# Mixture-of-experts stage on one core: twelve tiles sorted into blocks, four run densely through all experts

### What does this kernel compute?

```python
# T = 2048 tokens, d = 256, E = 16 experts, MOE_D = 176, K = 6
h = layernorm(x)
scores = softmax(h @ gate_w.T)
topk_w, topk_idx = top_k(scores, K)
cw = zeros((T, E)).at[arange(T)[:, None], topk_idx].add(topk_w)
for e in range(E):
    g = h @ w_gate[e].T
    u = h @ w_up[e].T
    y = y + cw[:, e:e + 1] * (silu(g) * u @ w_down[e].T)
out = x + y
```

### Which lines change?

Tiles 0 to 11 are sorted in one part into 87 blocks and all of them go to the DRAM sums. Tiles 12 to 15 are not sorted: each runs through all 16 experts, weighted with a share that is zero where the expert was not chosen, and its 16 products are summed in a PSUM bank of its own. The loop now runs over 151 items: 48 of tiles 12 to 14 (expert by expert), the 87 blocks, and 16 of tile 15. Three experts' weights are split on GpSimd ahead of the loop, and thirteen in three pieces each inside the first 42 steps, on ScalarE and VectorE. The table of A's rows and its gathers are gone. Of the merge, GpSimd adds three chunks and VectorE the fourth; all loads are issued from SyncE, the first chunk's into `h_rows`, the others into expert weights, after the fourth item of tile 15. Routing, the initial clearing and the index tables follow the new sizes.

```diff
-PARTS = ((0, 4), (4, NT))
-NPART = len(PARTS)
-BLOCKS = tuple((end - first) * TOPK + E - 1 for first, end in PARTS)
-FIRST_BLOCK = tuple(sum(BLOCKS[:q]) for q in range(NPART))
-TILES = sum(BLOCKS)
-NA, NB = BLOCKS
-TA = PARTS[0][1]
-TB = PARTS[1][1] - PARTS[1][0]
+TS = 12
+EARLY_DENSE = tuple(range(TS, NT - 1))
+LATE_DENSE = (NT - 1,)
+BLOCKS = TS * TOPK + E - 1
+ITEMS = ([(n, e) for e in range(E) for n in EARLY_DENSE] + [(None, t) for t in range(BLOCKS)]
+         + [(n, e) for e in range(E) for n in LATE_DENSE])
+FIRST = E * len(EARLY_DENSE)
+AFTER = FIRST + BLOCKS
+TOTAL = len(ITEMS)
...
-ON_POOL = 2
-EARLY = 12
-LATE_LOADS = (1, 4, 5, 9)
+ON_POOL = 3
+PIECES = ((0, GU), (GU, 2 * GU), (2 * GU, RAW))
 HIN = 7
 YBUF = 4
 SUMS = 3
-CHUNKS, CHUNK = 4, TB // 4
+CHUNKS, CHUNK = 4, TS // 4
 CHAIN = 15
...
+        dense_hi, dense_lo = ([t[:, n, :, :] for n in range(2)] for t in (hd_hi, hd_lo))
+        dense_hi, dense_lo = hT_hi + dense_hi, hT_lo + dense_lo
...
+        dense_rows = flat_w[:, (E - 1) * WS:(E - 1) * WS + (NT - TS) * D].rearrange("p (n d) -> p n d", d=D)
...
+        def piece_at(step):
+            count = step - len(EARLY_DENSE)
+            if 0 <= count < len(PIECES) * (E - ON_POOL):
+                return ON_POOL + count // len(PIECES), count % len(PIECES), count + 1
+            return None
+        def last_item(n):
+            return max(m for m, item in enumerate(ITEMS) if item[0] == n)
...
+                def dense_out(n):
+                    sp.wait_ge(s_dense, n - TS + 1)
+                    sp.dma_start(k.out_v[:, n, :], k.x[:, n, :]).then_inc(s_out, 16)
+                sp.dma_start(sum_rows(k, 0), k.x[:, 0:TS, :]).then_inc(k.x2_spilled, 16)
+                for e in range(RING, E):
                     split_done(sp, e - RING)
                     load_expert(sp, k, e)
...
+                for t in range(BLOCKS):
                     block_rows(t)
...
+                    if t - HIN - 2 in range(len(EARLY_DENSE)):
+                        dense_out(EARLY_DENSE[t - HIN - 2])
                 for a in range(SUMS):
-                    sp.wait_ge(s_acc[a], 16 * NB // SUMS)
-                for c in range(0, CHUNKS, 2):
+                    sp.wait_ge(s_acc[a], 16 * BLOCKS // SUMS)
+                for c in range(CHUNKS):
+                    if c == 1:
+                        sp.wait_ge(s_G2, AFTER + FIN_EXPERTS)
                     for a in range(SUMS):
                         sp.dma_start(fin(c, a), sum_rows(k, a)[:, CHUNK * c:CHUNK * (c + 1), :]).then_inc(s_fin[c], 16)
                 for c in range(CHUNKS):
...
+                    if c < CHUNKS - 1:
+                        sp.wait_ge(s_padd, 2 * c + 2)
+                    else:
+                        sp.wait_ge(s_add, 2)
+                    sp.dma_start(k.out_v[:, CHUNK * c:CHUNK * (c + 1), :], fin(c, 0)).then_inc(s_out, 16)
+                dense_out(NT - 1)
+                sp.wait_ge(s_out, 16 * (NT - TS + CHUNKS))
...
+                pool.wait_ge(s_slot, 1)
+                pool.wait_ge(s_row, TS)
+                for m in range(TS * TOPK):
+                    scatter(m)
                 pool.wait_ge(k.x2_spilled, 16)
...
+                for t in range(BLOCKS):
+                    add_rows(t)
+                for c in range(CHUNKS - 1):
+                    pool.wait_ge(s_fin[c], 16 * SUMS)
+                    for a in range(1, SUMS):
+                        nc.gpsimd.tensor_tensor(fin(c, 0), fin(c, 0), fin(c, a), ALU.add).then_inc(s_padd, 1)
+                        pool.wait_ge(s_padd, 2 * c + a)
...
+                offs = {}
+                def offset(m):
+                    n, e = ITEMS[m]
+                    if n is not None and m > 0 and ITEMS[m - 1][1] == e and ITEMS[m - 1][0] is not None:
+                        offs[m] = offs[m - 1]
+                        return
+                    at = e if n is None else BLOCKS + e
+                    offs[m] = pe.value_load(woff[0:1, at:at + 1], min_val=0, max_val=(E - 1) * WS)
+                def weights(m, col, count=D):
+                    return k.W[:, bass.ds(offs[m] + col, count)]
+                def front(m):
+                    n, e = ITEMS[m]
+                    if n is None:
+                        pe.wait_ge(s_lo, m - 2)
+                        h_hi, h_lo = hT_hi[m % 2], hT_lo[m % 2]
+                    else:
+                        h_hi, h_lo = dense_hi[n - TS], dense_lo[n - TS]
+                    if m < FIRST and n == EARLY_DENSE[0]:
+                        split_done(pe, e)
+                    if m >= 2:
+                        pe.wait_ge(s_a, m - 1)
+                    if m == 1:
+                        pe.wait_ge(s_ex, 2)
+                    out = psGU[m % 2]
                     for c in range(DC):
-                        hi = weights(off, OFF_HI + c * GU, GU)
-                        nc.tensor.matmul(out, hT_lo[t % 2][:, c, :], hi, start=(c == 0), stop=False)
-                        nc.tensor.matmul(out, hT_hi[t % 2][:, c, :], weights(off, OFF_LO + c * GU, GU),
+                        hi = weights(m, OFF_HI + c * GU, GU)
+                        nc.tensor.matmul(out, h_lo[:, c, :], hi, start=(c == 0), stop=False)
+                        nc.tensor.matmul(out, h_hi[:, c, :], weights(m, OFF_LO + c * GU, GU),
                                          start=False, stop=False)
-                        last = nc.tensor.matmul(out, hT_hi[t % 2][:, c, :], hi, start=False, stop=(c == DC - 1))
+                        last = nc.tensor.matmul(out, h_hi[:, c, :], hi, start=False, stop=(c == DC - 1))
                     last.then_inc(s_G1, 1)
...
+                def back(m):
+                    n, e = ITEMS[m]
+                    pe.wait_ge(s_lo, m + 1)
+                    if n is None:
+                        need(pe, s_y, e - 1)
+                        if e < 2:
+                            pe.wait_ge(s_dense, e + 1)
+                        out, first, final = psOut[e % 2], True, True
+                    else:
+                        out, first, final = psDense[n - TS], e == 0, e == E - 1
+                    buf = (m + 3) % 2
                     hi, lo = aT_hi[buf], aT_lo[buf]
...
+                    nc.tensor.matmul(out, lo[:, 0, :], weights(m, OFF_D0), start=first, stop=False)
+                    nc.tensor.matmul(out, hi[:, 0, :], weights(m, OFF_D0_LO), start=False, stop=False)
+                    nc.tensor.matmul(out, hi[:, 0, :], weights(m, OFF_D0), start=False, stop=False)
+                    nc.tensor.matmul(out, lo[:, 1, :], weights(m, OFF_D1), start=False, stop=False)
+                    nc.tensor.matmul(out, hi[:, 1, :], weights(m, OFF_D1), start=False, stop=final).then_inc(s_G2, 1)
+                pe.wait_ge(s_table, 1)
+                pe.wait_ge(s_dlo, 2)
                 offset(0)
...
+                for s in range(TOTAL + 2):
+                    if s < TOTAL:
+                        front(s)
+                    if s + 1 < TOTAL:
                         offset(s + 1)
-                    if s <= TILES:
-                        turned(s + 2)
+                    if 1 <= s <= TOTAL:
+                        turned(s - 1)
                     if s >= 2:
-                        back(s - 2, offs[s - 2])
+                        back(s - 2)
...
+                def piece_high(e, p):
+                    if p == 0:
+                        act.wait_ge(k.w_loaded[e % RING], 16 * (e // RING + 1))
+                    first, end = PIECES[p]
+                    nc.scalar.activation(k.W[:, e * WS + first:e * WS + end], k.stage[e % RING][:, first:end],
+                                         ACT.Copy).then_inc(s_whi, 1)
...
+                for n in range(NT):
                     row(n)
...
+                choice()
+                for i in range(TS // 2, NP):
+                    dense_low(i)
+                dense_choice()
...
+                def product(m):
+                    n, e = ITEMS[m]
+                    dve.wait_ge(s_sg, m + 1)
+                    if n is None:
+                        dve.wait_ge(s_share, e + 1)
+                        by = share[:, e % 4:e % 4 + 1]
+                    else:
+                        by = dense_share[:, n - TS, e:e + 1]
+                    if m >= 2:
+                        dve.wait_ge(s_T, m - 1)
+                    up, gate = psGU[m % 2], sg[m % 2]
+                    nc.vector.scalar_tensor_tensor(out=act_buf[:, m % 2, 0:P], in0=up[:, UP:GU], scalar=by,
                                                    in1=gate[:, 0:P], op0=ALU.mult, op1=ALU.mult)
...
+                def piece_low(e, p, count):
+                    stage, hi = k.stage[e % RING], k.W[:, e * WS:e * WS + RAW]
+                    low = k.W[:, e * WS + OFF_LO:(e + 1) * WS]
+                    first, end = PIECES[p]
+                    end = min(end, OFF_D1)
+                    dve.wait_ge(s_whi, ON_POOL + count)
```

(208 more changed lines are left out.)

353 lines of the change are left out of this document (105 added, 248 removed).

### Where does the old version spend its time?

One profiled execution on the slowest core, in us unless ns is written; L12 is line 12 of the kernel. 1 busy time (PEld: TensorE's weight loads), 2 busy tenths in 40 slices (PEclk: granted clock), 3 DMA queues, 4 the chain that ended last, 5 costly groups with the idle time before them and its releaser, 6 DMA issues.

```text
span 602.1 us, 13051 instructions
## 1 busy us (share of the span) xinstructions
PE 467.6 (78%) x3693; PEld 403.7 (67%) x3714; DVE 416.2 (69%) x1186; ACT 341.8 (57%) x737; POOL 421.6 (70%) x461
## 2 busy tenths in 40 slices
PE   3688999977878854741999992799999999999700
PEld 2467777753445543730999992799998889999600
DVE  5575877888999954876786761577767567767425
ACT  2486666554888963442676660567655566676400
POOL 4642958594887757677777776078888888888770
PEclk9898999998999985555799997799999999999955
DMA  9799996000000003685988763678888888997696
GB/s 320 319 294 326 328 327 204 2 1 1 2 2 1 1 0 127 190 288 175 346 288 256 246 206 109 186 134 148 149 150 140 148 142 143 156 147 121 71 313 236
DMA packets 71667, 101.49 MB, mean 169 GB/s; under 512 B 6960, under 2 KB 63024, under 8 KB 71216
## 3 DMA queue, kind: packets, MB, share of 16 engines
q1 hardware_dynamic: 52160, 68.52, 36.5%
q0 software_dynamic: 18288, 28.72, 24.1%
q10 hardware_dynamic: 1152, 3.41, 1.5%
HBM read 44.15 MB, written 56.46 MB: 167 GB/s over the span
## 4 chain that ended last, share of the span: by engine, by line
PE 26%; POOL 16%; issue 8%; DMA 7%; DVE 2%; POOLq 0%; SPq 0%; ACT 0%; ACTq 0%
POOL slots L1281 15%; PE psA L1428 4%; PE psA L1425 4%; PE psA L1426 4%; DMA sums<-x_tok,ids 4%; PE psT L1405 3%; PE psT L1409 3%; DMA w_experts<-sums 2%; PE psY L1439 2%; PE psY L1440 2%; PE psY L1441 2%; PE psY L1443 1%; PE psY L1442 1%; POOL sums L1307 1%; PE psLog L1352 1%
## 5 line engine op out<-in xcount | busy, mean ns | idle before, releaser
L1307 POOL DMA_INDIRECT sums<-x_tok,ids x87 | 134.8, 1549 | 46.1 <-ACT x_tok L1525 25.9
L1281 POOL DMA_INDIRECT slots<-h_rows,slot x96 | 100.5, 1046 | 32.0 <-issue 32.0
L1691 DVE TENSOR_TENSOR hp_lo<-psT,hp_hi 128x512 fp32r<-128x512 f32 (+1 forms) x129 | 87.5, 679 | 21.0 <-ACT hp_hi L1513 10.6
L1678 DVE SCALAR_TENSOR_TENSOR act<-psA,share,sg 128x128 f32<-128x128 f32 x126 | 44.2, 351 | 75.6 <-ACT sg L1520 75.2
L1513 ACT ACTIVATE hp_hi<-psT 128x512 fp32r<-128x512 f32 (+1 forms) x129 | 76.0, 589 | 14.1 <-PE psT L1409 5.7
L1425 PE MATMUL psA<-w_experts,hp_lo 128*128 x252 | 83.3, 331 | 0.7 <-DVE hp_lo L1691 0.7
L1428 PE MATMUL psA<-w_experts,hp_hi 128*128 x252 | 82.6, 328 | 0.0
L1426 PE MATMUL psA<-w_experts,hp_hi 128*128 x252 | 82.3, 327 | 0.0
L1525 ACT ACTIVATE x_tok<-psY 128x256 f32<-128x256 f32 x126 | 48.6, 386 | 45.7 <-DMA sums<-x_tok,ids 25.8
L1405 PE MATMUL psT<-ident,x_tok 128*128 128x128 f32 x252 | 50.2, 283 | 28.7 <-DVE act L1681 14.9
L1520 ACT ACTIVATE sg<-psA 128x176 f32<-128x176 f32 x126 | 39.9, 317 | 54.5 <-PE psA L1428 54.1
(11 more groups left out here) (227 smaller groups left out, 1300.1 us busy)
## 6 DMA issues: line engine op xcount, KB each, us to landing
x_tok<-slots SPq DMA_DIRECT2D x126, 144.0 KB
slots<-pad_row SPq DMA_DIRECT2D x1, 12528.0 KB, 58.2
w_stage<-in_expert_w_dram SPq DMA_DIRECT2D x16, 608.0 KB, 5.5
slots<-pad_row SPq DMA_DIRECT2D x1, 5616.0 KB, 19.9
y_rows<-x_tok SPq DMA_DIRECT2D x39, 128.0 KB, 2.9
sums<-pad_row SPq DMA_DIRECT2D x2, 1664.0 KB, 13.0
w_experts<-sums SPq DMA_DIRECT2D x6, 384.0 KB, 10.0
w_experts<-sums ACTq DMA_DIRECT2D x6, 384.0 KB, 10.9
```

What stands on the lines that cost most here:

```text
L1281: pool.indirect_dma_start(out=k.slots[q], out_offset=bass.IndirectOffsetOnAxis(ap=slot[:, n, j:j + 1], axis=0), in_=hrow[:, n, :], in_offs ...
L1307: pool.indirect_dma_start(out=k.sums[i % SUMS], out_offset=bass.IndirectOffsetOnAxis(ap=ids[:, i % IDS:i % IDS + 1], axis=0), in_=y[t % YB ...
L1691: nc.vector.tensor_tensor(hp_lo[:, i % 2, first:end, :], psT[i % 2][:, first:end, :], hp_hi[:, i % 2, first:end, :].bitcast(F32), ALU.subt ...
```

### What were the times without the change?

| what | before |
|---|---|
| time, median of 3 runs | 602.62 us (600.77 to 606.38) |
| profiled execution, time | 603.92 us |
| its span in the trace | 602.1 us |
| TensorE busy | 467.6 us (78%) |
| GpSimd busy | 421.6 us (70%) |
| VectorE busy | 416.2 us (69%) |
| ScalarE busy | 341.8 us (57%) |
| mean granted TensorE clock | 0.896 |
| `slots` scatters on GpSimd | 96, 1,046 ns each |
| `sums` adds on GpSimd | 87, 1,549 ns each |

### Did it help?

| what | before | after |
|---|---|---|
| time, median | 603.42 us (600.77 to 606.38, 4 runs) | 577.59 us (577.42 to 578.15, 4 runs) |
| span of the profiled execution | 602.1 us | 576.4 us |
| TensorE busy | 467.6 us (78%) | 500.1 us (87%) |
| GpSimd busy | 421.6 us (70%) | 381.6 us (66%) |

A forecast was written before the change was run, and what follows sets the result against it. Routing and scatter, block loop (TensorE sets the pace) and merge follow one another: last scatter about 355, 87 blocks end near 536, late items plus 28 us to 564, end about 580; predicted 582 us, range 571 to 598.

The forecast's parts named there:

- Scatters set the start of the blocks: Before the block loop: first scatter at 259, 72 scatters at 1.35 us, last at about 355, 18 us earlier than before.
- the price of the larger routing: Routing of twelve tiles instead of four: 11 us for four more pairs, about 3 us for more VectorE operations.
- 48 dense items fit under the scatters: TensorE ahead of the blocks: 48 early items at 1.78 us take 85 us, from about 267 to 352.
- The danger named, items of 2.6 us: Weight splitting and half clock stretch dense items; 48 take 125 us, time about 611 us; slower by over 1%: chance 0.08.
- the remaining 87 blocks run up to about 553.9: Block loop of the kernel before: after the last scatter at 373.1, TensorE runs 87 blocks, 2.00 us apart, to about 553.9.
- 20 us of drain are covered: Behind the last block: late dense items add 28 us, last adds and most of the merge run under them, covering 20 us.
- 16 us that the sum put behind the late tile's items: End of the kernel: late dense items finish at 564, the end comes at about 580.

### Why was the prediction right in its size, and where a step failed?

The prediction was 582 us with a range of 571 to 598; 577.59 was measured. The main cause of the gain is that the 87 blocks start 18.1 us earlier, because 72 scatters instead of 96 stand ahead of them: 94.2 us of scatters instead of 128.4, against a routing that takes 14.5 us longer. Counted from the start of the routing, which varies between executions, they start 21.2 us earlier. With 24 scatters more (into a table that nothing reads) the changed kernel's blocks started 30.0 us later, and it took 605.57 us.

- **Scatters set the start of the blocks.** Forecast: the first scatter at 259, the last at about 355, 18 us earlier than before. Measured: 262.3, 356.5, 16.6 us earlier. The mechanism was right, and so was the price of the larger routing (14 us put, 14.5 measured). The other 3.1 us of the later first scatter had gone before the routing began, at a point where two traces of the kernel before, one of them with only its later gathers left out, lie 4.9 us apart. Another 1.8 us were gained because TensorE went on 2.2 us after the last landing, where it took 4.0 before: there SyncE issued part B's first load and, behind it, a store of part A's rows, for whose landing ScalarE waited.
- **48 dense items fit under the scatters.** Forecast: 1.78 us each, 267 to 352. Measured: TensorE began at 264.6, stopped at 348 with the 48th still to come, and waited 13.1 us for the scatters. The first 47 came 1.77 us apart on the mean, as did the late items, beside which no weights are split (557.89 to 564.97 for four): splitting thirteen experts' weights inside these steps did not stretch them. The half clock held for the first products of the first two items (granted 0.50, 1.2 GHz, from 264 to 267 us; 1.00, 2.4 GHz, from 268 on). The danger named, items of 2.6 us, did not come.
- **The step that failed: "the remaining 87 blocks run up to about 553.9", at 2.00 us each.** That is where the chain of waits leaves TensorE for the queue of adds, not where TensorE stops. It worked on until 568, the last product came at 565.3, and the blocks were 2.076 us apart on the mean, since the gathers among the adds held GpSimd's queue up. The pace of 2.00 was read at 550 us, when the last of these gathers was over (498.8). So the loop had 7.0 us to lose, which the prediction put at nothing: leaving out the 12 gathers of the loop and VectorE's sums of their rows in the kernel before brought the 87 blocks from 178.5 to 171.5 us.
- **The drain, from the last block to the end, was mis-sized by the same reading.** Forecast: 48 us behind the last block before, about 44 after, so that 20 us of drain are covered. Measured, from the last product: 36.8 before, 36.2 after. Of the 16 us that the sum put behind the late tile's items 2.6 were left (TensorE's last matmul ended at 573.8 of 576.4). The principle held: leaving out the late tile's 16 items saves 4.3 us of time, not 28, and putting all four tiles ahead of the blocks costs 7.7 us. But the drain itself gave back 0.6 us, not 4.

The loop gave 7 us more than forecast and the drain 3 less, and the two partly cancel. That the total came out 4 us from the forecast is therefore in part luck. The start of the blocks, which carries most of the gain, was forecast by the mechanism that the runs showed.

### What carries over to other kernels?

Where a serial queue releases the next stage, its number of entries sets the time: take entries out, and put work that does not need them under it, as long as it fits (here 48 items did and 64 did not). An extra operation in an in-order queue that nearly sets the pace is not free though the engine shows idle time: adds of 1.85 us beside blocks of 2.00 left no room for a gather of 1.4 us at every fourth block, and the loss showed only some 32 us after the first gather (401.7, first wait up to 434.29). Where a chain of waits leaves an engine, look whether that engine has stopped before taking the time for its end (here the chain left TensorE at 553.9, and it worked until 568).

### What did the hardware show beside that?

VectorE's add of a 128x768 merge chunk took 0.96 us in the kernel before. In the changed kernel GpSimd adds its own chunks meanwhile, and the chain has VectorE's two adds as:

```profile
565.88 2.34 DVE w_experts L1715
568.24 0.97 DVE w_experts L1715
```

GpSimd's last add ended at 559.82 + 7.58 = 567.40. With 24 scatters more, where GpSimd's adds were over at 595.86, VectorE's two took 1.94 us together from 595.76; that is the greater part of the 2 us by which that drain was shorter. The Trainium skill, SBUF — State Buffer (section SBUF: two separate sides), says that VectorE with two SBUF inputs and a GpSimd operation that reads SBUF exclude each other for a whole instruction; the 1.4 us more, less than one GpSimd add of 1.84 us, agree with that. So does the run without the late tile, where it went both ways: VectorE's first add took 0.99 us from 564.72, GpSimd's last add, started at 565.0, took 2.39 us where its others took 1.80, and VectorE's second, from 565.74, took 2.44.

In VectorE's order the products of the late tile's last two items stand behind this pair of adds, and the chain that ends last runs through them. So the pair is part of what the tile costs; how large a part was not tried.
